# Moving the jump of TensorE's loop from behind the projections to in front of them

**Profiler page.** The page is one execution under the profiler, slowest core; times in us unless marked ns, Lnnn a source line. Parts: engine busy times, 40 slices in busy tenths (PEclk is TensorE's granted clock), DMA queues, the critical chain, the costliest instruction groups (busy, mean ns, idle before and its releaser), DMA issues.

```text
span 1714.3 us, 54301 instructions
## 1 busy us (share of the span) xinstructions
PE 1660.8 (97%) x22528; PEld 1330.5 (78%) x22528; DVE 1335.4 (78%) x1608; ACT 606.9 (35%) x913; POOL 873.9 (51%) x912
## 2 busy tenths in 40 slices
PE   7999999999999999999999999999999999999985
PEld 6887887878878788888887878788787877888864
DVE  3888787777878878888888778778778777778665
ACT  5333333333433333334443333333333333333321
POOL 2445454554544555546666545445444445455455
PEclk9999999999999999999999999999999999999998
DMA  6344444434444344364554334334433433443333
GB/s 210 81 119 125 112 122 129 120 115 118 128 127 112 115 135 118 118 174 119 165 147 114 100 101 111 102 89 110 109 92 100 115 97 100 105 107 88 91 84 88
DMA packets 126576, 197.58 MB, mean 115 GB/s; under 512 B 19344, under 2 KB 60304, under 8 KB 126352
## 3 DMA queue, kind: packets, MB, share of 16 engines
q1 hardware_dynamic: 126352, 194.14, 40.8%
HBM read 76.62 MB, written 50.33 MB: 74 GB/s over the span
## 4 chain that ended last, share of the span: by engine, by line
PE 95%; DVE 2%; issue 1%; POOL 1%; DMA 0%; ACT 0%; POOLq 0%; SPq 0%; DVEq 0%
PE ps_d L421 29%; PE ps_d L423 28%; PE ps_d L422 28%; PE ps_s L442 6%; PE ps_y L460 5%; POOL e_s L805 0%; DVE row_max L674 0%; DVE e_s L678 0%; DVE e_s L667 0%; DMA w_stage<-wqkv 0%; DMA x_res<-hidden 0%; DVE xt_l L714 0%; DVE row_sum L683 0%; DVE stats L767 0%; DVE x_res L762 0%
## 5 line engine op out<-in xcount | busy, mean ns | idle before, releaser
L421 PE MATMUL ps_d<-xt_h,wqk_l 128*128 128x512 f32 x1024 | 410.5, 401 | 9.5 <-DVE xt_l L714 9.5
L423 PE MATMUL ps_d<-xt_h,wqk_h 128*128 128x512 f32 x1024 | 408.9, 399 | 0.0
L422 PE MATMUL ps_d<-xt_l,wqk_h 128*128 128x512 f32 x1024 | 404.8, 395 | 0.0
L805 POOL TENSOR_TENSOR e_s<-e_s,row_inv 128x1024 f32<-128x1024 f32 x128 | 241.2, 1906 | 133.3 <-DVE row_inv L687 133.3
L811 POOL TENSOR_TENSOR v_s<-v_s,b_v 128x512 f32<-128x512 f32 x128 | 167.4, 1309 | 235.6 <-ACT v_s L579 235.5
L850 POOL TENSOR_TENSOR x_res<-x_res,b_p 128x512 f32<-128x512 f32 x128 | 193.5, 1514 | 139.5 <-DMA x_res<-hidden 73.4
L714 DVE TENSOR_TENSOR xt_l<-x_in,xt_h 128x512 fp32r<-128x512 f32 x128 | 172.5, 1351 | 112.8 <-ACT xt_h L562 112.4
L421 PEld LDWEIGHTS ps_d<-xt_h,wqk_l 128*128 128x128 f32 x1024 | 193.0, 189 | 57.1 <-DVE xt_l L714 9.5
L422 PEld LDWEIGHTS ps_d<-xt_l,wqk_h 128*128 128x128 f32 x1024 | 193.3, 189 | 46.8
L690 DVE STREAM_TRANSPOSE t_p<-e_s 128x512 f32<-128x512 f32 x256 | 167.1, 691 | 79.3 <-POOL e_s L805 79.2
L423 PEld LDWEIGHTS ps_d<-xt_h,wqk_h 128*128 128x128 f32 x1024 | 193.3, 189 | 45.0
(11 more groups left out here) (43 smaller groups left out, 2231.6 us busy)
## 6 DMA issues: line engine op xcount, KB each, us to landing
p_t<-t_p SPq DMA_DIRECT2D x512, 128.0 KB
x_in<-x_t SPq DMA_DIRECT2D x64, 256.0 KB, 3.1
x_res<-x SPq DMA_DIRECT2D x64, 256.0 KB, 2.8
hidden<-z_s SPq DMA_DIRECT2D x64, 256.0 KB, 2.0
hidden_t<-z_t SPq DMA_DIRECT2D x64, 256.0 KB, 2.2
x_in<-hidden_t SPq DMA_DIRECT2D x256, 64.0 KB, 2.0
x_res<-hidden SPq DMA_DIRECT2D x64, 256.0 KB, 2.7
out<-z_s SPq DMA_DIRECT2D x64, 256.0 KB, 2.1
```

Source lines behind the costliest of these rows:

```text
L421: nc.tensor.matmul(ps, lhs_l(t), rhs_h(t), start=(t == 0), stop=False)
L422: nc.tensor.matmul(ps, lhs_h(t), rhs_l(t), start=False, stop=False)
L423: last = nc.tensor.matmul(ps, lhs_h(t), rhs_h(t), start=False, stop=(t == KT - 1))
L805: nc.gpsimd.tensor_tensor(e, e, row_inv[b][:].unsqueeze(2).to_broadcast([P, H, NODES]), ALU.mult).then_inc(normed, 1)
```

**Timings so far.**

| what | value |
|---|---|
| time, median of 3 runs | 1725.98 us (1724.01 to 1727.66) |
| profiled execution, its own time | 1716.19 us |
| its span | 1714.3 us |
| TensorE (PE) busy | 1660.8 us, 97% |
| VectorE (DVE) busy | 1335.4 us, 78% |
| ScalarE (ACT) busy | 606.9 us, 35% |
| GpSimd (POOL) busy | 873.9 us, 51% |
| mean granted clock of TensorE | 0.993 |

**Computes.**

```
x: (128, 64, 512) float32, adj: (64, 64); two layers of
    qkv = x @ Wqkv + bqkv                      # 16 heads of 32
    scores = einsum(q, k) / sqrt(32); masked by adj + eye; softmax
    y = einsum(attn, v)
    x = layernorm(x + (y @ Wproj + bproj))
```

**Patch.** The projections of a slot's two tiles are issued at the head of the next slot, so the order on TensorE stays what it was while the loop's jump stands between V and the projections. TensorE's first iteration of each layer is written out, so five iterations per layer stay in its loop. The last two projections stand behind the loop.

```diff
@@ in slots(s) of the tensor block
                 more = s.has(s.tile_pair(tiles[0]))
+                if s.has(-BOTH):
+                    if s.fixed and s.j == 0 and s.k == BOTH:
+                        pe.wait_ge(wp_low, 2 * s.layer + 2)
+                    for plus in range(-BOTH, 0):
+                        pe.wait_ge(yl_kept, s.count(plus + 1) + YL_CREDIT)
+                        if s.has(plus + BOTH):
+                            pe.wait_ge(v_copied, s.count(plus + BOTH + 1))
+                        project(s, plus)
+
                 if s.has(BOTH):
...
-                if s.k == 0:
-                    pe.wait_ge(wp_low, 2 * s.layer + 2)
-                for plus in range(BOTH):
-                    pe.wait_ge(yl_kept, s.count(plus + 1) + YL_CREDIT)
-                    if s.has(BOTH):
-                        pe.wait_ge(v_copied, s.count(plus + BOTH + 1))
-                    else:
-                        pe.wait_ge(z_copied, s.count(plus - BOTH + 1) + ZS_CREDIT)
-                    project(s, plus)
-
-            run_slots(pe, slots)
+            run_slots(pe, slots, peel=1)
+            last = Slot(LAYERS - 1, LOOPS, UNROLL - BOTH)
+            for plus in range(BOTH):
+                pe.wait_ge(yl_kept, last.count(plus + 1) + YL_CREDIT)
+                pe.wait_ge(z_copied, last.count(plus - BOTH + 1) + ZS_CREDIT)
+                project(last, plus)
```

**Predicted.** TensorE was taken to bound the kernel; ten jumps cost 16.9 us idle plus 1.66, 1.53 and 2.4 us of slower work, 22.5 us. 1725.98 - 22.5 = 1703.5 us, called 1704 us, between 1700 and 1712.

**Effect.** Change in run time: -1.7%.

The changed kernel took 1696.76 us (1695.87 to 1697.17, 4 runs) against 1725.99 us, a ratio of 0.983 (0.9813 to 0.9847). The profiled execution took 1696.94 us, so here profile and timing agree. The profiled execution before did not: it took 1716.19 us, 9.8 us less than the median of the timed ones.

A forecast was written before the change was run, and what follows sets the result against it.

The forecast's parts named there:

- the jump's stall is on the path and would be covered: At the eight remaining jumps, 24 projections (5.7 us) behind outlast the 3.1 us fetch; all 22.5 us of jump cost is on the path.
- peeling drops two jumps outright: In TensorE's loop, writing out one iteration of each layer removes two of the ten jumps; no separate size given.
- the clock's term: Slower work behind the ten jumps: 1.66 and 1.53 us where the clock fell to 0.94, 2.4 us in the other eight.
- the reason for the cover: Behind each jump, 5.7 us of projections exceed the 3.1 us fetch; 24 are fewer than the 51 matmuls on hand.
- some twenty times the pace of dense matmuls: Scores behind the jump eat instructions that much faster: 51 in 0.80 us against projections at 0.24 us each, leaving the fetch uncovered.
- The way to no gain that was named: At eight jumps the 128 scores still stall, moved waits cost 5 us: 1727 us; chance within 0.2% 0.04, slower 0.02.

**Why the gain was forecast rightly in kind and too small in size.**

**The main cause.** TensorE ran out of instructions at each jump of its loop, and all of the gain is that. With the loop written out in full and nothing else changed the kernel took 1697.22 us, against 1726.93 us for the kernel before beside it and 1696.76 us for the change. That the idle time is a fetch of instructions is inferred. The profile calls it "issue"; it comes with the jump, moves with it and goes with it; it stands at the same matmul in every iteration of a layer's loop; and the queue that carries instructions moved 197 packets with ten jumps, 193 with eight and 177 with none. The Trainium skill (Runtime: NRT & Kernel Launch, Instruction fetch mechanics) says that a taken branch whose target isn't on hand makes the engine wait for a fetch; the trace agrees where the jump stood behind the mix, with 4.50 us of idle time right behind it. In the kernel before, the 2.30 us at the first jump came only after 51 matmuls behind the jump had run.

**Right: the jump's stall is on the path and would be covered.** The forecast said that 24 projections behind the jump, 5.7 us, outlast the fetch, so that the 2 us gaps among the scores vanish. They did: in the changed kernel's trace the eight stretches with a jump are longer than 25.77 us by 1.2 us together, and the 128 scores run in one piece.

**Right: peeling drops two jumps outright.** With one iteration per layer written out and the jump left between the projections and the scores, the kernel took 1720.11 us, 6.8 us less than the kernel before, and its other eight jumps still idled for 14.7 us.

**Wrong: the size of the clock's term.** The sum took 16.9 us of idle time and 5.6 us of slower work behind it (1.66 and 1.53 us where the clock fell to 0.94, 0.30 us in each of the other eight), 22.5 us in all, from one profiled execution. Within that execution the sum was right: its ten stretches are 22.6 us longer than ten of 25.77 us. But the execution was a lucky one: it took 1716.19 us at a mean granted clock of 0.993, and every timed one took at least 1720.53 us, at 0.991 or less wherever the clock was recorded. In another execution of the kernel before, of 1727.91 us, the clock fell in six stretches of ten instead of two, and the slower work was 14.4 us in place of 5.6 us; with 18.7 us of idle time the ten jumps cost 33.1 us. The changed kernel keeps 1.2 us of that, which makes 31.9 us, and the spans of the two traces differ by 1726.1 - 1695.1 = 31.0 us. The timed medians differ by 29.2 us. The sign that was passed over stood in the table: a sum taken from an execution of 1716 us was subtracted from a median of 1726 us, with nothing said about the 9.8 us between them. Taken from its own execution the same sum gives 1716.19 - 22.5 = 1693.7 us, 3 us from the 1696.76 us that were measured.

**Wrong in part: the reason for the cover.** The forecast gave it to the work behind the jump alone and took it as given that the loop's head is on hand, with 51 matmuls. The runs point to the dense work in front as the reason why it is. With the mix's small matmuls in front of the jump and 48 dense ones behind it, the kernel took 1745.39 us, with 4.6 us of idle time at each of eight jumps. With dense work in front and the scores behind, as in the kernel before, 51 scores ran at once in layer 0 and 119 in layer 1, and the gap came after them. By this reading there are two waits to cover: one for the head of the loop, by what is queued in front, and one for what follows it, by slow work behind. The changed place has V's 24 matmuls for the first and the 24 projections for the second. That V stood in front was no part of the forecast's reasons, and so far the cover was luck. No run varied how much dense work is needed on either side, or where in memory the loop's code begins; why the gap came behind 51 scores in one layer and 119 in the other stays open.

**A reading that was off.** The forecast put the scores at some twenty times the pace of dense matmuls. Its own numbers, 0.80 us for 51 against 0.24 us each, give fifteen; nothing else in the sum hangs on it.

**The way to no gain that was named** (the projections don't refill the queue for the 128 scores) did not come: in the changed kernel no "issue" stands ahead of the scores, whose only wait is 0.8 us, once, for Q.

**What to carry to other kernels.**

On an engine that sets the time, put the loop's jump where slow instructions stand on both sides, and not beside a burst of small ones. Well placed, it cost here no more than no jump at all (1696.76 against 1697.22 us). Before a cost read from a trace is subtracted from a measured time, compare the traced execution's own time with the median: where they differ, the trace shows another amount of the very thing that varies, here the clock behind the stalls.

**What the runs showed of the hardware that was not expected.**

Behind gaps of about the same length in one and the same kernel the clock fell in one execution and not in another (the first trace took 1716.19 us, the second 1727.91 us). In layer 0 of the kernel before, idle times of 2.00 and 2.16 us left it at 1.00 in the first trace, while 1.70 and 1.92 us brought it to 0.94 and 0.89 of the stretch in the second; in its layer 1 a gap of 1.54 us left it at 1.00 in the first, while in the second one of 1.53 us, with 0.29 us ahead of the same scores, brought it to 0.94, and gaps of 1.81 and 1.80 us left it at 1.00. A stall's price spreads with that: in layer 0 the stretches of both traces are longer than 25.77 us by 2.14 to 2.46 us where the clock held and by 3.50 to 5.25 us where it fell. The Trainium skill (TensorE: Matmul & The Clock Gate, Part 1: The HAM clock gate) says that TensorE goes to half its 2.4 GHz when idle; matmuls behind the gaps that start every 0.43 us in place of every 0.235 us, at about half the pace, agree.

A jump with small work in front was worse than expected: up to 5.1 us of idle time, more than twice the longest stall with dense work in front (2.4 us).
